# Self keys packed in 6 transfers a block, and the causal mask written to the score bank by ScalarE from the third block on

**Trace summary.** One profiled execution on the slowest core, in us unless ns is written; L12 is line 12 of the kernel. 1 busy time (PEld: TensorE's weight loads), 2 busy tenths in 40 slices (PEclk: granted clock), 3 DMA queues, 4 the chain that ended last, 5 costly groups with the idle time before them and its releaser, 6 DMA issues.

```text
span 483.9 us, 13250 instructions; the slowest of 8 cores (476.8 to 483.9 us)
## 1 busy us (share of the span) xinstructions
PE 430.7 (89%) x5154; PEld 365.2 (75%) x5154; DVE 358.3 (74%) x979; ACT 228.4 (47%) x521; POOL 231.7 (48%) x308
## 2 busy tenths in 40 slices
PE   7866767978899988999999999999899999879995
PEld 7755656866678867888788878887788778647884
DVE  3755798979868698978897779778858686576433
ACT  3434536542375537444754375444553653442432
POOL 3774735431274634445735563564254424402665
PEclk9999798989899999999999999999999999998999
DMA  7537444121322331222132220522120121002201
GB/s 202 133 112 188 124 111 126 53 66 51 115 68 59 82 91 37 89 55 70 41 132 68 64 69 8 162 55 67 65 75 8 58 89 35 3 23 89 89 1 45
DMA packets 43850, 37.23 MB, mean 77 GB/s; under 512 B 5644, under 2 KB 40844, under 8 KB 42764
## 3 DMA queue, kind: packets, MB, share of 16 engines
q1 hardware_dynamic: 43788, 36.38, 25.6%
HBM read 21.38 MB, written 2.16 MB: 49 GB/s over the span
## 4 chain that ended last, share of the span: by engine, by line
PE 38%; DVE 23%; SPq 11%; POOL 8%; DMA 8%; issue 7%; ACT 4%; POOLq 0%; DVEq 0%; ACTq 0%
PE gate_up_bank L1238 10%; SPq L638 8%; PE down_bank L1238 6%; PE setup_bank L1238 5%; PE score_bank L1421 5%; DVE top_score L1137 4%; PE out_bank L1450 3%; DMA x_halves<-in_wide 2%; PE score_bank L1238 2%; DVE gated L1204 2%; POOL hidden_c L798 2%; SPq L642 2%; PE out_bank L1289 1%; DMA coef_rows<-coef_scratch_ffn 1%; POOL hidden_lo L803 1%
## 5 line engine op out<-in xcount | busy, mean ns | idle before, releaser
L803 POOL TENSOR_TENSOR hidden_lo<-hidden_c,hidden_hi 128x256 f16<-128x256 f32 x70 | 46.9, 670 | 87.9 <-ACT hidden_hi L945 87.1
L1238 PE MATMUL gate_up_bank<-xT_hi_ffn,wide_hi 128*128 128x256 f16 x280 | 77.5, 277 | 0.0
L1238 PE MATMUL gate_up_bank<-xT_lo_ffn,wide_hi 128*128 128x256 f16 x280 | 77.4, 276 | 0.0
L1238 PE MATMUL gate_up_bank<-xT_hi_ffn,wide_lo 128*128 128x256 f16 x280 | 77.3, 276 | 0.0
L1137 DVE TENSOR_REDUCE top_score<-score_bank 128x4 f32<-128x512 f32 x102 | 68.3, 683 | 8.2 <-PE score_bank L1421 7.4
L910 ACT ACTIVATE probs<-score_bank 128x512 f32<-128x512 f32 x102 | 59.6, 597 | 26.4 <-PE score_bank L1421 24.5
L798 POOL TENSOR_TENSOR hidden_c<-hidden,coef_rows 128x256 f32<-128x256 f32 x56 | 40.8, 728 | 53.3 <-DVE hidden L1214 53.2
L1204 DVE SCALAR_TENSOR_TENSOR gated<-tanh_sb,gate_up_bank 128x256 f32<-128x256 f32 x70 | 29.1, 415 | 30.7 <-ACT tanh_sb L931 30.5
L770 POOL TENSOR_SCALAR_AFFINE_SELECT probs<-probs 128x512 f32<-128x512 f32 x64 | 40.9, 650 | 18.8 <-ACT probs L910 18.4
L945 ACT CAST hidden_hi<-hidden_c 128x256 f16<-128x256 f32 x70 | 28.3, 404 | 42.6 <-POOL hidden_c L798 40.9
L931 ACT ACTIVATE tanh_sb<-gate_up_bank 128x256 f32<-128x256 f32 x70 | 26.7, 382 | 26.2 <-PE gate_up_bank L1238 25.9
(11 more groups left out here) (288 smaller groups left out, 1250.0 us busy)
## 6 DMA issues: line engine op xcount, KB each, us to landing
coef_rows<-coef_scratch_ffn SPq DMA_DIRECT2D x7, 1024.0 KB, 4.9
x_in<-in_x SPq DMA_DIRECT2D x8, 256.0 KB, 3.0
ctxT_in<-in_ctxT SPq DMA_DIRECT2D x16, 128.0 KB, 3.5
q_packed_selfo<-self_qk_hi SPq DMA_DIRECT2D x64, 32.0 KB
k_packed_selfo<-self_qk_hi SPq DMA_DIRECT2D x64, 32.0 KB
x_again<-in_x SPq DMA_DIRECT2D x8, 256.0 KB, 4.8
k_packed_crosso<-cross_qk_hi SPq DMA_DIRECT2D x32, 64.0 KB, 2.4
q_packed_crosso<-cross_qk_hi SPq DMA_DIRECT2D x32, 64.0 KB, 2.4
```

What stands on the lines that cost most here:

```text
L803: nc.gpsimd.tensor_tensor(f.hidden_lo[:, n % 2, :], f.hidden_c[:, n % 2, :], f.hidden_hi[:, n % 2, :], ALU.subtract).then_inc(f.hidden_lo_ ...
L1238: last = mm(dst, a, b, start=(n == 1 and not opened), stop=(closes and n == 3 * len(pairs)), skip_group_check=True)
```

**Old kernel.**

- time, median of 3 runs: 487.78 us (486.14 to 488.16)
- profiled execution: own time, and span of its slowest core: 485.64 us, 483.9 us
- TensorE (PE) busy: 430.7 us, 89%
- VectorE (DVE) busy: 358.3 us, 74%
- GpSimd (POOL) busy: 231.7 us, 48%
- ScalarE (ACT) busy: 228.4 us, 47%
- chain that ended last, by engine: PE 38%, DVE 23%, SPq 11%, POOL 8%, DMA 8%, issue 7%, ACT 4%
- DMA issues of packed self keys: 64 from the high half, 32 from the low half
- granted TensorE clock, mean of the slowest core: 0.978

**Reference program.**

```python
x = x + self_attn(layernorm(x))        # x: 128 sequences x 128 tokens x 256
x = x + cross_attn(layernorm(x), ctx_1024)
x = x + experts(layernorm(x))

# self_attn: 16 heads of 16
lat = layernorm(x @ W_dkv) * ln_gamma + ln_beta
k = apply_rope(heads(lat @ W_uk)); v = heads(lat @ W_uv); q = apply_rope(heads(x @ W_q))
scores = einsum('bhqd,bhkd->bhqk', q, k) / sqrt(16)
scores = where(tril(ones((t, t))), scores, -inf)
out = softmax(scores) @ v
```

**Modification.** Self keys: the rows of the packed tile are put in another order (product, half of the head, half of the features), for keys and queries alike, so that one transfer moves 16 rows of keys from all 128 rows of a half; a block has 6 such transfers in place of 12. Self queries keep 12. From block 2 on, the four matmuls with the identity that wrote the causal mask into the score bank are gone; a new ScalarE step, "seed", waits until the bank is free and copies the mask there, and the score matmuls add to it. The orders of the engines are others: those of ScalarE have 48 steps more, and TensorE's has fewer warming steps (M) at the start. The diff, without the two versions of ORDER:

```diff
--- before.py
+++ after.py
@@ -115,7 +115,7 @@
             steps += [(z, kind, n) for kind in ("scores", "top", "weights", "exp")] + [(*m, n) for m in masks]
     else:
         for n in groups:
-            steps += [(z, "scores", n), (z, "top", n)]
+            steps += ([(z, "seed", n)] if z == SELF_OUT else []) + [(z, "scores", n), (z, "top", n)]
         steps += [(z, kind, s) for kind in ("top_split", "top_turn", "top_copy", "top_pack")]
         for n in groups:
             steps += [(z, "weights", n), (z, "exp", n)] + [(*m, n) for m in masks]
@@ -214,7 +214,7 @@
     POOL: ("pad", "rstd", "add_b4", "context_lo", "mask", "latent_rstd", "rotary_add", "rotary_lo", "scale", "split_lo"),
     SCALAR: ("weight_hi", "constants", "norm_hi", "rotary_hi", "latent_hi", "values_copy", "context_hi",
              "keys_hi", "queries_hi",
-             "top_copy", "exp", "out_copy", "feature_hi", "router_exp", "tanh", "coef_copy", "split_hi"),
+             "seed", "top_copy", "exp", "out_copy", "feature_hi", "router_exp", "tanh", "coef_copy", "split_hi"),
     VECTOR: ("weight_lo", "moments", "normalise", "norm_lo", "rotary_mul", "latent_moments",
              "latent_normalise", "latent_lo", "keys_lo", "queries_lo", "values_add", "top", "top_split", "divide", "feature_lo", "residual", "rank",
              "choose", "product", "result"),
...
@@ -536,7 +537,7 @@
         values_ready = {SELF_OUT: signal("self_values_ready"),
                         CROSS_OUT: signal("cross_values_ready")}
         moves = {SELF_OUT: 4 * PRODUCTS, CROSS_OUT: 2 * PRODUCTS}
-        keys_packed = {z: signal(f"keys_packed_{tag[z]}", moves[z], 16) for z in ATT}
+        keys_packed = {z: signal(f"keys_packed_{tag[z]}", 2 * PRODUCTS, 16) for z in ATT}
         queries_packed = {z: signal(f"queries_packed_{tag[z]}", moves[z], 16) for z in ATT}
 
         ctx_loaded = signal("ctx_loaded", KT, 16)
@@ -554,6 +555,7 @@
             return {z: [signal(f"{name}_{tag[z]}{s}", per_block) for s in range(NSEQ)] for z in ATT}
 
         scored = by_sequence("scored", GROUPS)
+        seeded = [signal(f"seeded{s}", GROUPS) for s in range(NSEQ)]
         maxed = by_sequence("maxed", GROUPS)
         masked = [signal(f"masked{s}", GROUPS) for s in range(NSEQ)]
         TOP_HI, TOP_LO, TOP_TURNED, TOP_COPIED = range(1, 5)
@@ -588,6 +590,15 @@
                 return sources[name][kt * P:(kt + 1) * P, c:e], hi[:, kt, c:e], lo[:, kt, c:e]
             return sources[name][:, c:e], hi[:, c:e], lo[:, c:e]
 
+        def scores_free(engine, z, kind, b, s):
+
+            if (z, kind, b) in ATTENTION_BEFORE[s]:
+                before, its_kind, its_block = ATTENTION_BEFORE[s][z, kind, b]
+                if its_kind == "scores" and its_block not in PROMPT[before]:
+                    engine.wait_ge(top_steps[before][s].sem, top_steps[before][s].at(phased(before, its_block)))
+                else:
+                    engine.wait_ge(exped[before][s].sem, exped[before][s].at(its_block))
+
         def phased(z, b):
 
             return b - sum(p < b for p in PROMPT[z])
@@ -629,17 +640,22 @@
                     sp.wait_ge(halves_done[part].sem, halves_done[part].at(b, k))
                     for place in PLACES[what][part]:
                         src = halves[part]
-                        for half in range(2):
-                            r = half * ROWS + place * HD
-                            to = dst[:, half, :, :] if what == QUERIES else dst
-                            if z == SELF_OUT:
-                                n = HD // 2
-                                for a in range(2):
-                                    sp.dma_start(to[r + a * n:r + (a + 1) * n, :, :],
-                                                 src[half * (P // 2):(half + 1) * (P // 2), 2 * what + a, :]
-                                                 ).then_inc(packed_sem, 16)
-                            else:
-                                sp.dma_start(to[r:r + HD, :, :], src[:, 2 * what + half, :]).then_inc(packed_sem, 16)
+                        for c in range(2):
+                            rows = src[:, 2 * what + c, :]
+                            if z == CROSS_OUT:
+                                r = c * ROWS + place * HD
+                                to = dst[:, c, :, :] if what == QUERIES else dst
+                                sp.dma_start(to[r:r + HD, :, :], rows).then_inc(packed_sem, 16)
+                                continue
+
+                            r = (2 * place + c) * HD
+                            if what == KEYS:
+                                sp.dma_start(dst[r:r + HD, :, :], rows).then_inc(packed_sem, 16)
+                                continue
+                            n = HD // 2
+                            for half in range(2):
+                                sp.dma_start(dst[r + half * n:r + (half + 1) * n, half, :, :],
+                                             rows[half * (P // 2):(half + 1) * (P // 2), :]).then_inc(packed_sem, 16)
 
             def load_chunk(n):
 
@@ -890,6 +906,16 @@
                     nc.scalar.copy(ident_bf[:, :], ident[:, :])
                     nc.scalar.copy(ident_h[:, :], ident[:, :])
                     nc.scalar.mul(minus_ident[:, :], ident[:, :], -1.0).then_inc(constants_scaled, 1)
+                if kind == "seed":
+                    s, g = divmod(n, GROUPS)
+                    banks = score_banks(z, b, s)
+                    if g == 0:
+                        scores_free(act, z, "scores", b, s)
+                    elif g >= len(banks):
+
+                        act.wait_ge(maxed[z][s].sem, maxed[z][s].at(b, g + 1 - len(banks)))
+                    nc.scalar.copy(banks[g % len(banks)][:, :].rearrange("p (h k) -> p h k", h=HG),
+                                   causal_bf[:, :].unsqueeze(1).to_broadcast([P, HG, SEQ])).then_inc(seeded[s].sem, 1)
                 if kind == "top_copy":
                     banks = score_banks(z, b, n)
                     act.wait_ge(top_steps[z][n].sem, top_steps[z][n].at(phased(z, b), TOP_TURNED))
@@ -1257,15 +1283,6 @@
                     released = setup_released[before]
                     pe.wait_ge(released.sem, released.at(its_block))
 
-            def scores_free(z, kind, b, s):
-
-                if (z, kind, b) in ATTENTION_BEFORE[s]:
-                    before, its_kind, its_block = ATTENTION_BEFORE[s][z, kind, b]
-                    if its_kind == "scores" and its_block not in PROMPT[before]:
-                        pe.wait_ge(top_steps[before][s].sem, top_steps[before][s].at(phased(before, its_block)))
-                    else:
-                        pe.wait_ge(exped[before][s].sem, exped[before][s].at(its_block))
-
             weights_seen = [0]
 
             def weights_split(b, chunks):
@@ -1381,20 +1398,23 @@
                             pe.wait_ge(keys_packed[z].sem, keys_packed[z].at(b))
                             if b == 0 and z == SELF_OUT:
                                 pe.wait_ge(constants_scaled, 1)
-                            scores_free(z, kind, b, s)
+                            if z == CROSS_OUT or prompt:
+                                scores_free(pe, z, kind, b, s)
                         elif prompt:
 
                             pe.wait_ge(maxed[z][s].sem, maxed[z][s].at(b, g))
-                        elif g >= len(banks):
+                        elif g >= len(banks) and z == CROSS_OUT:
 
                             pe.wait_ge(maxed[z][s].sem, maxed[z][s].at(b, g + 1 - len(banks)))
+                        if z == SELF_OUT and not prompt:
+                            pe.wait_ge(seeded[s].sem, seeded[s].at(phased(z, b), g + 1))
                     elif prompt:
                         if g >= 1:
 
                             pe.wait_ge(exped[z][s].sem, exped[z][s].at(b, g))
                     else:
                         if g == 0:
-                            scores_free(z, kind, b, s)
+                            scores_free(pe, z, kind, b, s)
                             if b < 4:
                                 pe.wait_ge(units_ready, 4 * 16)
                             pe.wait_ge(top_packed[z][s].sem, top_packed[z][s].at(phased(z, b)))
@@ -1406,7 +1426,7 @@
                     else:
                         bank = banks[g % len(banks)]
                     masks = kind == "scores" and z == SELF_OUT
-                    if masks:
+                    if masks and prompt:
                         for k in range(HG):
                             mm(bank[:, k * SEQ:(k + 1) * SEQ], ident_bf[:, :], causal_bf[:, :],
                                start=(k == 0), stop=False, skip_group_check=True)
```

More of the change, by code:

```diff
@@ L233 @@
     SYNC: (
-        "WWKIWIWWIWUKWIKZWWIIUWKWXIIIIISXTKSFDIKCIITIXSSKKDKFCIFTIXSSIDCIIFFSTKXIKSDKCFFSKITXISCKFDFTSXDSCKFF"
+        "IWUKWWIWWIWWKKIWWIIWKUIZWKXIISIIXTFSDIICKITKSXSDCIIFFSKTXIISDCKKFIFITISXSDKCFFKSTIKXSICFDFTKXSSDCFFK"
         "XDCFFGFG"),
     POOL: (
```

(35 more changed lines are left out.)

**Predicted.** SyncE's queue was taken to set the end in the first 100 us, later mostly TensorE. Sum: 487.8 - 4.5 (packing) - 5.6 (masks) + 2 (copies) = about 479.7 us; 471 to 489 in 8 of 10 cases.

**After the run.** Change in run time: -2.3%.

The kernel takes 475.31 us with the change (median of 4 runs) against 487.22 us before (median of 4). The ratio of the comparable runs is 0.9766, 95% interval 0.9736 to 0.9796: faster by 11.4 us of 487. One of the four runs lies at 485.83 us, with two cores of one die at a granted clock of 0.91; the ratio leaves it out.

The account below looks back on a forecast made before the run.

Parts of the forecast that it names:

- 18 fewer issues: SyncE's queue, three blocks packed at the start: 11.7 us less queue, at most some 7.6 us in the chain, 4.5 taken.
- 48 sets of mask matmuls: TensorE from the third block on: four matmuls a set, 0.22 us each, 10.6 us leave; 5.6 us counted as gain.
- The copy's turn of the bank: Score bank: ScalarE's copy between freeing maximum and refilling matmuls lengthens each turn some 0.5 us, 24 times per sequence; 2 us charged.
- The rival: One score bank per sequence paces attention; copies delay the expert chain, 17 us against 10 gained: about 494 us; slower overall 0.15.

**Why the prediction was right, and where its terms were off.**

The prediction was 479.7 us, range 471 to 489, faster with a chance of 0.74; measured were 475.31 us against 487.22, or by the ratio 11.4 us less (9.9 to 12.9) where 8.1 were forecast. Differences below are taken from such ratios to the kernel before, times 487. The main cause of the gain is SyncE's queue: with six transfers of self keys a block in place of twelve, and nothing else changed, the kernel took 479.45 us, ratio 0.9874 (0.9838 to 0.991), 6.1 us less. The rest, 5.3 us, comes from the mask moved from TensorE to ScalarE in orders made for it: with the mask put back on TensorE in the changed kernel it took 480.7 us, ratio 0.9892 against 0.9766, or 6.1 us more.

- *The packing transfers set the end in the first 100 us, and 18 fewer issues are worth 4.5 us.* The mechanism holds: SyncE's share of the chain of waits fell from 11% to 3% with the packing alone, and to 1% with the whole change. The size holds for the old orders, if a little low: 6.1 us with an interval of 4.4 to 7.9. The prediction counted only the three blocks packed at the start, and there that is what the trace shows: the store of the experts' coefficients of a block, which marks how far the kernel has come, is 3.1 us earlier at the first block, 4.6 us at the second, and hardly more later. Too small was this step for the new orders, which the changed kernel has: with 12 transfers put back there, the kernel lost 17.7 us, of which 6.1 were there at the first block's coefficients and 10.6 more came by those of the third and fourth: the transfer of the row maxima, and later that of the queries of cross attention, stood in SyncE's queue behind keys of self attention, and TensorE waited 3.7 and 3.2 us for them.
- *48 sets of mask matmuls, 10.6 us of TensorE's time, of which 53% shows, as TensorE holds that share of the chain of waits: 5.6 us.* The size came out: with the masks back the kernel lost 6.1 us, with an interval of some 3 us to either side. The working behind it is not shown, and in part the number was luck. TensorE's busy time rose by 6.8 us in the mean of the eight cores, not by 10.6. And the loss didn't come at the pace of the mask work: at the fifth block's coefficients, where 45 of 48 sets were done, it was 1.6 us, where 53% of their 9.9 us would have been 5.2; 2.7 us came between these and the next.
- *The copy's turn of the bank costs 2 us.* Not found. With neither copies nor matmuls for the mask the kernel took 475.79 us, ratio 0.9782 (0.9745 to 0.9819) against 0.9766 with the copies. So 3.6 us net were forecast for the mask where 6.1 us were measured, and the 2 us charged are most of the difference.
- *The rival: the bank paces attention and the copies wait in ScalarE's fixed order, 494 us.* It did not happen in the kernel after, yet it exists: with both parts of the change in the orders of before the kernel took 489.08 us, ratio 1.006 (1.0033 to 1.0088), 9.1 us more than with the packing alone, and TensorE's matmuls stood 10.9 us for the copies against 1.9 us. So the placement of the steps decides between the two outcomes; one placement in the old orders was tried.
- *The orders had no term in the sum.* They need none of their own: with 6 transfers and masks on TensorE, new orders (0.9892) and old ones (0.9874) agree within their intervals. But they are tied to the other two parts. With both parts undone and the new orders kept the kernel took 497.61 us, ratio 1.0229, and TensorE stood for the same two transfers, 3.1 and 2.6 us. The effects so don't add up, and the 6.1 us of packing and 5.3 us of mask with orders are one way to split the gain, along the path old orders, packing, then the rest.

Open: which of the displaced steps in the new orders spares TensorE the wait for the copies, which wait carries the mask's 6.1 us, and how little the copies could cost in the old ones. The granted clock also differs a little (0.978 on the slowest core before, 0.985 after, 0.989 with the packing alone; from 0 to 50 us 1.00, 0.97 and 0.93, from 50 to 100 us 0.90, 0.97 and 0.97); part of what the packing brings may be this clock, and no run separates the two.

**What to carry to other kernels.**

Where one engine issues all transfers, count issues and not bytes: halving their number helped the start and, in the new orders, two later transfers on which TensorE waited at the end of the same queue. Before an order of steps is changed, look for what stands in that queue ahead of a transfer that the busiest engine needs at once. Work that leaves the busiest engine can be estimated by the share of the chain of waits that the engine holds (here 53% of 10.6 us, against 6.1 us measured), but this one agreement doesn't prove the method, as the saving didn't come where the work was. And the engine that takes the work over has to be reached in time: in the orders made for the old kernel the same move cost 9.1 us. The Trainium skill, page "DMA: Bandwidth & Descriptors", section "Rules for kernel authors", says that spreading transfers over several issuing engines doesn't help bandwidth and only saves sequencer issue time; issue time is what was short here, and no run tried it.

**What the runs showed of the hardware.**

A transfer of twice the bytes was issued no slower: 583 ns for 64 KB of keys read from 128 partitions, against 613 ns for 32 KB read from 64 partitions. ScalarE's copy of bfloat16 from SBUF into PSUM, the source repeated four times along a step of zero, took 594 ns for 128x512, and its exponential from PSUM into SBUF 599 ns.

TensorE's granted clock fell around a wait: in the changed kernel with 12 key transfers put back, TensorE was busy for 3.3 of 7 us, and the granted clock went from 1.00 to 0.88 in them and to 0.68 in the 8 us after.

The score matmuls that follow a copy of the mask have no start flag, so they are meant to add to what ScalarE wrote into the bank. No run shows that they do: the largest score over all keys serves the softmax as well as the largest over the allowed ones, and GpSimd still masks the exponentials, so the output doesn't depend on the mask in the bank. The Trainium skill, page "PSUM — Partial Sum Buffer", section "The four PSUM rules", says that ScalarE's writes leave the bits that choose between adding and overwriting as they are, so that what was written counts only where an earlier matmul left the bit set, and is overwritten where an earlier matmul with the start flag left it clear. Ahead of 47 of the 48 copies the last four matmuls into the bank wrote its whole width. Ahead of the first copy for the second sequence of the last block it is the turning of cross attention's maxima, one matmul with the start flag over 128 of the 512 columns. Whoever takes this copy over to a kernel whose output needs the added values should check that case.
